# Decoder layer on one core: another order at the seam between cross attention and feed-forward, and the last normalisation of x on ScalarE for three batches

## The chip, the core and the metric

The kernel runs on 1 core of a Trainium2 chip. A time is the device time of one execution in microseconds (us). TensorE (PE in the profile) multiplies matrices and transposes, VectorE (DVE), ScalarE (ACT) and GpSimd (POOL) work on elements, SyncE (SP) issues transfers. Each engine takes its instructions in program order and waits on semaphores. Results of TensorE are in PSUM, eight banks of 128 x 512 fp32; everything else is in SBUF.

## What is computed

One decoder layer with normalisation behind each part, on x of 8 x 256 x 512 in fp32:

```
x = layernorm(x + self_attention(x))          # 16 heads of 128, rotary, causal product, signed softmax
x = layernorm(x + cross_attention(x, ctx))    # 16 heads of 32, masked keys,
                                              # layernorm with gamma and beta, residual scale inside
x = layernorm(x + ffn(x))                     # quantised linear 512 -> 2048, gelu,
                                              # layernorm, quantised linear 2048 -> 512
```

The quantised linear layer scales each token's row by 127 / max|row|, rounds it to whole numbers, multiplies with weights rounded to -1, 0, 1, and scales back:

```
scale = 127 / clip(max|x|, 1e-5);  xq = clip(round(x * scale), -128, 127) / scale
```

## The kernel before

x lies in `acc` as 16 tiles of 128 tokens x 512, two tiles a batch. The program has three parts, which every engine runs one after the other: `self_attention`, `cross_attention` and `feed_forward`. The change touches the second and the third.

**Cross attention** runs over b = -1 to 7. Each engine has an `emit(b, par)` of four quarters i = 0 to 3 (`CH` = 4 chunks of four heads each); `LAST` is 7. In quarter i TensorE computes the scores of chunk i of batch b (`score`, into four banks), mixes the values of the chunk before (`mix`), computes the output of batch b-1 (`output`, one half of the tokens in quarter 1 and one in quarter 2, both into the bank `psO`) and a part of the projections of batch b+1 (`PARTS[i]`). VectorE clips the scores (`clip`), divides the mixed values by the sums (`norm`), adds the output's bias and takes its statistics (`take_y`). ScalarE takes the exponentials (`exps`), copies the projections out (`take_k`, `take_q`), and rounds the mixed values (`round_o`), whose remainder GpSimd makes (`split_o`); `output` needs both.

What follows the output of a batch is a chain across the engines: GpSimd takes the root (`root(1, b)`), ScalarE multiplies y by its factor and adds its shift (`scale_y`, four tiny operations and two of 128 x 512), GpSimd multiplies by gamma, adds beta and adds y to x (`finish_y`, six operations of 128 x 512), VectorE takes the statistics of the sum (`sum_statistics`), GpSimd the root (`root(2, b)`), VectorE normalises x (`x2_norm`, L1225) and takes its largest absolute value (`x2_max`, L1231). `scale_y(b-1)` and `finish_y(b-1)` are in quarter 3 of batch b; `x2_norm` and `x2_max` come one batch later. For batches 5 to 7 parts of this chain lie behind the last quarter; they are handed over in `tail` and called from the loop of the third part.

**Feed-forward** runs over t, one tile of 128 tokens each. VectorE makes the scales of the quantisation ahead of it (`scales(g)`, nine operations on a few columns each, L1653 to L1673, for tiles 0-7, 8-11 and 12-15); it makes reciprocals too, which TensorE transposes (`turn_recips`, L1585) and ScalarE copies out (`take_recips`, L1779), since they multiply the bias row in the matmul. GpSimd quantises tile t+3, a transfer transposes it. Then for tile t:

- TensorE: `up(t, f)` for four groups f (L1601, L1602), into the banks that held the scores; `down(t-3)` (L1613).
- ScalarE: two gelus (L1788), the square with its sum (L1797), then `round_h` (L1803) and `cut_h` (L1810) of tile t-1.
- VectorE: `mean(t)` (L1697) as soon as both gelus are there, `scale_gamma` (L1707), `take_y(t-3)` (L1741), `norm_h` (L1716) and `scale_h` (L1722).
- GpSimd: quantising (L1678, L1685), `bias_acc` (L1841), `root_h` (L1846, L1851), `scale_out`, `norm_y` (L1870).

The order on each engine is written out by hand; the pieces of `tail` are called at fixed t. The gelu waits for TensorE and, on ScalarE, for everything called before it. As an example ScalarE's loop, with L1330 to L1338 inside `scale_y`:

```
for t in range(TILES + 1):
    if live(t):
        gelu(t, 0)
        gelu(t, 1)
        square(t)
    if t == 0:
        tail["round_o"]()
    if live(t - 1):
        round_h(t - 1)
        cut_h(t - 1)
    if t == 3:
        tail["scale_y"]()
```

## Time and profile before

| what | value |
|---|---|
| median of 3 runs | 1491.19 us (1490.83 to 1493.47) |
| the profiled execution | 1493.26 us, its span 1491.5 us |
| TensorE busy | 1401.8 us, 94% |
| VectorE busy | 1208.9 us, 81% |
| ScalarE busy | 802.6 us, 54% |
| GpSimd busy | 671.2 us, 45% |
| mean granted clock of TensorE | 0.977 |

All times of the rows are us from the span's start. A row of the timeline gives the start, the duration, the engine, the line of the kernel, the operation, what it writes and reads, how many instructions are merged, and in brackets how long the engine had been idle and what released it. Cross attention ends and feed-forward begins near 1290 us. A row of the windows view gives the stretch, its length, the busy us (and instructions) of PE, PEld (weight loads), DVE, ACT and POOL, then the granted clock, the DMA share and GB/s. The granted clock is a share of 2.4 GHz. A row of the groups gives the forms, the count, busy us and mean ns of one, then the idle time before and its releaser.

### The profile page before, as it was taken

To read this page: it belongs to the slowest core of one execution; us is meant where nothing else is said; L and a number is where in the kernel's file an instruction comes from. 1 tells how busy PE (TensorE), PEld (TensorE's weight loads), DVE (VectorE), ACT (ScalarE), POOL (GpSimd) and SP (SyncE) were. 2 spreads that over 40 slices of the span, in tenths; PEclk is the share of its full clock that TensorE was granted. 3 is DMA by queue.
4 is the path that set the end of the run, shared out by engine and by line. 5 is a ranking of instruction groups with operands and counts; after the bars stand their busy time and mean duration, and the time that the engine had idled before them with its cause. 6 is when DMAs were issued, how large, how long until landed. Compare 5 with 4: busy or idle time off the path is not lost.

```text
span 1491.5 us, 25455 instructions
## 1 busy us (share of the span) xinstructions
PE 1401.8 (94%) x8597; PEld 1096.6 (74%) x8610; DVE 1208.9 (81%) x1997; ACT 802.6 (54%) x1798; POOL 671.2 (45%) x760
## 2 busy tenths in 40 slices
PE   8999999999999999999999999979999999788885
PEld 6888888888888888888888888767777777332232
DVE  6888878888888888878888888735788888899996
ACT  6444544444445444555455455445555555577784
POOL 6534334335244334443433433262244443659784
PEclk9999999999999999999999999989999999798998
DMA  7301101101011010021012111230000003124433
GB/s 268 115 15 43 58 1 43 56 16 42 28 43 43 29 43 15 15 71 58 32 48 82 38 49 43 71 113 30 16 15 16 14 0 140 52 39 76 95 82 92
DMA packets 73478, 79.95 MB, mean 54 GB/s; under 512 B 46102, under 2 KB 46614, under 8 KB 72988
## 3 DMA queue, kind: packets, MB, share of 16 engines
q1 hardware_dynamic: 73372, 78.73, 17.6%
q8 instruction: 43, 0.70, 0.2%
q14 instruction: 63, 0.52, 0.1%
HBM read 59.83 MB, written 8.40 MB: 46 GB/s over the span
## 4 chain that ended last, share of the span: by engine, by line
PE 51%; DVE 29%; issue 10%; POOL 5%; ACT 3%; DMA 1%; DVEq 1%; POOLq 0%; SPq 0%
PE psum L344 10%; PE psum L346 9%; PE psum L345 9%; DVE rope_b L543 6%; PE psum L992 4%; PE psum L994 3%; PE psum L993 3%; DVE total_e L556 3%; DVE p L552 3%; PE psum L388 3%; DVE acc L586 3%; DVE s L524 2%; PE psum L409 2%; PE psum L1060 2%; DVE rope_a L543 2%
## 5 line engine op out<-in xcount | busy, mean ns | idle before, releaser
L776 POOL TENSOR_TENSOR qk<-rope_a,rope_b 128x512 f32<-128x512 f32 x128 | 176.7, 1381 | 550.9 <-DVE rope_b L543 550.9
L344 PE MATMUL psum<-x_hi,w_hi 128*128 128x512 f32 x512 | 210.3, 411 | 2.2 <-DVE x_lo L484 2.2
L346 PE MATMUL psum<-x_hi,w_lo 128*128 128x512 f32 x512 | 201.3, 393 | 0.0
L345 PE MATMUL psum<-x_lo,w_hi 128*128 128x512 f32 x512 | 200.5, 392 | 0.0
L543 DVE SCALAR_TENSOR_TENSOR rope_b<-psum,qk_bias,sin 64x512 f32<-64x512 f32 x256 | 192.0, 750 | 3.7
L642 ACT ACTIVATE e<-s 128x384 f32<-128x384 f32 x128 | 66.3, 518 | 230.0 <-DVE s L524 230.0
L524 DVE SCALAR_TENSOR_TENSOR s<-psum,tri 128x384 f32<-128x384 f32 x128 | 70.7, 553 | 120.6 <-PE psum L388 120.5
L344 PE MATMUL psum<-w_hi,x_hi 128*128 128x256 f32 x512 | 147.5, 288 | 1.2 <-DVE v L566 1.2
L345 PE MATMUL psum<-w_lo,x_hi 128*128 128x256 f32 x512 | 144.7, 283 | 0.0
L346 PE MATMUL psum<-w_hi,x_lo 128*128 128x256 f32 x512 | 144.6, 282 | 0.0
L656 ACT ACTIVATE e<-p 128x128 f32<-128x128 f32 x128 | 39.3, 307 | 186.3 <-DVE p L552 186.3
L344 PE MATMUL psum<-w_hi,z_hi 128*128 128x512 f32 x256 | 109.9, 429 | 17.7 <-DVE acc L586 15.0
L783 POOL TENSOR_TENSOR p<-p,inv 128x128 f32<-128x128 f32 (+1 forms) x256 | 121.7, 507 | 8.7 <-DVE inv L560 8.7
L552 DVE TENSOR_TENSOR p<-e,sgn 128x384 f32<-128x384 f32 x128 | 120.0, 977 | 1.4 <-ACT e L649 0.4
L1346 ACT ACTIVATE xe<-xe,mask_now 128x1024 f32<-128x1024 f32 x64 | 78.9, 1238 | 74.2 <-DVE xe L1140 74.2
L346 PEld LDWEIGHTS psum<-x_hi,w_lo 128*128 128x128 f32 x512 | 96.7, 189 | 21.9
L543 DVE SCALAR_TENSOR_TENSOR rope_a<-psum,qk_bias,cos 128x512 f32<-128x512 f32 x128 | 95.4, 745 | 20.2 <-PE psum L346 18.9
L344 PEld LDWEIGHTS psum<-x_hi,w_hi 128*128 128x128 f32 x512 | 97.0, 189 | 19.9 <-DVE x_lo L484 1.6
L345 PEld LDWEIGHTS psum<-x_lo,w_hi 128*128 128x128 f32 x512 | 97.3, 190 | 17.6
L346 PE MATMUL psum<-w_hi,z_lo 128*128 128x512 f32 x256 | 100.7, 393 | 0.0
L345 PE MATMUL psum<-w_lo,z_hi 128*128 128x512 f32 x256 | 100.6, 393 | 0.0
L344 PEld LDWEIGHTS psum<-w_hi,x_hi 128*128 128x128 f32 x512 | 97.2, 190 | 2.8 <-DVE v L566 1.7
(187 smaller groups left out, 3793.8 us busy)
## 6 DMA issues: line engine op xcount, KB each, us to landing
stage<-w_self_dram SPq DMA_DIRECT2D x64, 256.0 KB, 2.8
w_raw<-w_ffn_dram SPq DMA_DIRECT2D x32, 512.0 KB, 3.6
acc<-x_dram SPq DMA_DIRECT2D x4, 1024.0 KB, 5.8
w_signs<-w_sign SPq DMA_DIRECT2D x16, 256.0 KB, 2.1
c_raw<-ctxT_dram SPq DMA_DIRECT2D x8, 512.0 KB, 3.5
xstage<-w_cross_dram SPq DMA_DIRECT2D x16, 256.0 KB, 3.0
w<-w_signs SPq DMA_DIRECT2D x2, 2048.0 KB, 12.1
out_dram<-yb SPq DMA_DIRECT2D x16, 256.0 KB, 2.2
```

Source lines behind the costliest of these rows:

```text
L344: pe.matmul(ps, ah, bh, start=n == 0, stop=False)
L345: pe.matmul(ps, ah, bl, start=False, stop=False)
L346: last = pe.matmul(ps, al, bh, start=False, stop=n == len(pairs) - 1)
L388: pe.matmul(psS[b][:, P:LW], q[:, b * S + P:(b + 1) * S], kk[:, b * S:(b + 1) * S], start=True, stop=True).then_inc(scores, 1)
L524: nc.vector.scalar_tensor_tensor(s[:, b, :], psS[b][:, 0:LW], SELF_SCALE, tri[:], ALU.mult, ALU.mult).then_inc(s_ready, 1)
L543: last = nc.vector.scalar_tensor_tensor(dst[o, which, :].rearrange("p (b s) -> p b s", b=2), ps[i, :].rearrange("p (b s) -> p b s", b=2), ...
L552: nc.vector.tensor_tensor(p[:, b, :], e[:, b, :], sgn[:, b, :], ALU.mult).then_inc(p_ready, 1)
L642: nc.scalar.activation(e[:, b, :], s[:, b, :], ACT.Abs)
L776: nc.gpsimd.tensor_tensor(qk[:, k % 2, which, :], rope_a[:, which, :], rope_b[:, which, :], ALU.add).then_inc(qk_ready, 1)
L783: last = nc.gpsimd.tensor_tensor(p[:, b, cols], p[:, b, cols], inv[:, b, rows:rows + 1].broadcast_to([P, n]), ALU.mult)
L992: pe.matmul(ps, ah, bh, start=n == 0, stop=False)
L1346: nc.scalar.activation(part, part, ACT.Exp, scale=mask_now[:, par, kt, 0:1], bias=mask_now[:, par, kt, 1:2]).then_inc(e_ready, 1)
```

## The change

- In every batch, `scale_y` on ScalarE and `finish_y` on GpSimd move from quarter 3 of the next batch to quarter 0 of the one after it: ahead of the first exponential there, and behind `split_o`.
- In batch 7, `output` of batch 6 moves from quarters 1 and 2 to quarters 2 and 3, and there ahead of `mix`; `take_y` follows it, behind `norm`, and the statistics of batch 5's sum come in quarter 3.
- `scales(0)` moves from quarter 2 to quarter 1 of batch 6. The first two `turn_recips` move from the head of feed-forward into quarter 2 of batch 7, the first two `take_recips` into quarter 3, ahead of its exponentials.
- `x2_norm` of batches 5, 6 and 7 is no longer done by VectorE. A new `late_norm` on ScalarE makes a factor and a shift for each tile and computes factor times value plus shift: three tiny operations and two of 128 x 512 a batch. It stands behind `cut_h` of t = 0, 3 and 5; `x2_max` of these batches stays on VectorE, at t = 1, 4 and 6.
- `scales(1)` moves from ahead of t = 0 to t = 1, `sum_statistics(6)` from t = 1 to t = 2. `scale_y(6)` and `finish_y(6)` are now in the tail, on ScalarE at t = 0 and on GpSimd at t = 1; the roots move with them.

```diff
@@ -888,8 +888,8 @@
         rstd_s = sb("rstd_s", [P, 2])
-        less = sb("less", [P, 2, 2])
-        shift = sb("shift", [P, 2, 2])
+        less = sb("less", [P, 3, 2])
+        shift = sb("shift", [P, 3, 2])
         less_rs = sb("less_rs", [P, 1])
@@ -935,6 +935,7 @@
         last_step = sem("last_step")
+        x2_shifted = sem("x2_shifted")
@@ -1099,12 +1100,18 @@
                     pb, pc = before(b, i)
+                    if isinstance(b, int) and b == LAST and i > 1:
+                        output(b - 1, 1 - par, i - 2)
                     if live(pb):
...
                         turn_x(b + 1, 1)
-                    if i in (1, 2) and live(b, 1):
+                    if isinstance(b, int) and b == LAST:
+                        if i == 2:
+                            ahead["turn_recips"](pe, 0)
+                            ahead["turn_recips"](pe, 1)
+                    elif i in (1, 2) and live(b, 1):
                         output(b - 1, 1 - par, i - 1)
@@ -1252,9 +1259,18 @@
                             x1_statistics(b + 1)
+                    if isinstance(b, int) and b == LAST:
+                        if i > 1:
+                            take_y(b - 1, 1 - par, i - 2)
+                        if i == 3:
+                            sum_statistics(b - 2)
+                        continue
                     if i == 1:
...
                             take_y(b - 1, 1 - par, 0)
+                        if isinstance(b, int) and b == LAST - 1:
+                            ahead["consts"](dve)
+                            ahead["scales"](dve, 0)
                         if live(b + 1):
@@ -1262,9 +1278,6 @@
                             sum_statistics(b - 2)
-                        if isinstance(b, int) and b == B - 2:
-                            ahead["consts"](dve)
-                            ahead["scales"](dve, 0)
                     if i == 3 and live(b, 2):
@@ -1272,7 +1285,7 @@
                         sum_statistics=lambda: sum_statistics(LAST - 1),
-                        x2=lambda b: (x2_norm(b), x2_max(b)))
+                        x2_max=x2_max)
@@ -1338,6 +1351,20 @@
+            def late_norm(b):
+                n = b - (B - 3)
+                act.wait_ge(rooted[2], b + 1)
+                nc.scalar.activation(less[:, 2, :], rstd[:, 2, :], ACT.Identity, scale=-1.0).then_inc(x2_shifted, 1)
+                act.wait_ge(x2_shifted, n * 3 + 1)
+                for j in range(2):
+                    nc.scalar.activation(shift[:, 2, j:j + 1], mv[:, 2, j, 0:1], ACT.Identity, scale=less[:, 2, j:j + 1]
+                                         ).then_inc(x2_shifted, 1)
+                act.wait_ge(x2_shifted, n * 3 + 3)
+                for j in range(2):
+                    tile = acc[:, tile_at(b, j), :]
+                    nc.scalar.activation(tile, tile, ACT.Identity, scale=rstd[:, 2, j:j + 1],
+                                         bias=shift[:, 2, j:j + 1]).then_inc(x2_ready, 1)
+
             def exps(b, par, c, kt):
@@ -1353,8 +1380,11 @@
                 for i in range(CH):
-                    if i == 3 and live(b, 1):
-                        scale_y(b - 1, 1 - par)
+                    if i == 0 and live(b, 2):
+                        scale_y(b - 2, par)
+                    if i == 3 and isinstance(b, int) and b == LAST:
+                        ahead["take_recips"](act, 0)
+                        ahead["take_recips"](act, 1)
                     if live(b):
@@ -1391,7 +1421,7 @@
                 emit(b, b % 2)
-            tail.update(round_o=lambda: round_o(LAST, LPAR, CH - 1), scale_y=lambda: scale_y(LAST, LPAR))
+            tail.update(round_o=lambda: round_o(LAST, LPAR, CH - 1), scale_y=lambda b: scale_y(b, b % 2), late_norm=late_norm)
@@ -1445,7 +1475,7 @@
                 for i in range(CH):
-                    if i == 3 and live(b, 2):
+                    if i == 3 and live(b, 2) and not (isinstance(b, int) and b == LAST):
                         root(2, b - 2, (x2_ready, (b - 2) * 2))
@@ -1455,8 +1485,8 @@
                         split_o(pb, par if i else 1 - par, pc)
-                    if i == 3 and live(b, 1):
-                        finish_y(b - 1, 1 - par)
+                    if i == 0 and live(b, 2):
+                        finish_y(b - 2, par)
                     if i == 2:
@@ -1467,7 +1497,7 @@
             bodies(pool, emit)
-            tail.update(split_o=lambda: split_o(LAST, LPAR, CH - 1), finish_y=lambda: finish_y(LAST, LPAR),
+            tail.update(split_o=lambda: split_o(LAST, LPAR, CH - 1), finish_y=lambda b: finish_y(b, b % 2),
                         root_y=lambda: root(1, LAST, (scaled, LAST * 2)),
@@ -1578,13 +1608,6 @@
         def tensor(pe):
-            def turn_recips(j):
-                pe.wait_ge(s["r_split"], 3 * part_of(4 * j) + 3)
-                ps = psR[:, (j % 2) * 256:(j % 2 + 1) * 256].bitcast(BF16)
-                for i in range(4):
-                    last = pe.transpose(ps[0:6, i * P:(i + 1) * P], recips[:, 4 * j + i, :], ident_b[:])
-                last.then_inc(s["r_turned"], 1)
-
             def up(t, f):
@@ -1614,16 +1637,12 @@
             tail = env["tail"]
-            pe.wait_ge(s["fconsts"], 1)
-            pe.wait_ge(env["shared_sems"]["kq_out"], B * 8)
-            turn_recips(0)
-            turn_recips(1)
             pe.wait_ge(env["shared_sems"]["clipped"], TILES * 4)
...
                 if t == 6:
-                    turn_recips(2)
+                    turn_recips(pe, 2)
                 if t == 9:
-                    turn_recips(3)
+                    turn_recips(pe, 3)
                 for f in range(4):
@@ -1685,7 +1704,23 @@
-        env["ahead"].update(consts=consts, scales=scales,
+        def turn_recips(pe, j):
+            pe.wait_ge(s["r_split"], 3 * part_of(4 * j) + 3)
+            if j == 0:
+                pe.wait_ge(s["fconsts"], 1)
+                pe.wait_ge(env["shared_sems"]["kq_out"], B * 8)
+            ps = psR[:, (j % 2) * 256:(j % 2 + 1) * 256].bitcast(BF16)
+            for i in range(4):
+                last = pe.transpose(ps[0:6, i * P:(i + 1) * P], recips[:, 4 * j + i, :], ident_b[:])
+            last.then_inc(s["r_turned"], 1)
+
+        def take_recips(act, j):
+            act.wait_ge(s["r_turned"], max(j, 1) + 1)
+            nc.scalar.copy(rT[:, 4 * j:4 * j + 4, :].rearrange("p t n -> p (t n)"),
+                           psR[:, (j % 2) * 256:(j % 2 + 1) * 256].bitcast(BF16)[0:6, :]
+                           ).then_inc(s["rT_ready"], 1)
+
+        env["ahead"].update(consts=consts, scales=scales, turn_recips=turn_recips, take_recips=take_recips,
                             quantise_x=lambda pool, t: (round_x(pool, t), cut_x(pool, t)))
@@ -1748,7 +1783,6 @@
             tail = env["tail"]
-            scales(dve, 1)
             for t in range(TILES + 3):
@@ -1756,30 +1790,25 @@
                 if t == 1:
-                    tail["sum_statistics"]()
+                    tail["x2_max"](B - 3)
+                    scales(dve, 1)
                 if t == 2:
...
                     tail["take_y"](1)
+                    tail["sum_statistics"]()
                 if live(t - 3):
                     take_y(t - 3)
-                if t == 3:
-                    tail["x2"](B - 2)
                 if t == 4:
+                    tail["x2_max"](B - 2)
                     tail["finish"]()
                 if t == 6:
-                    tail["x2"](B - 1)
+                    tail["x2_max"](B - 1)
                     scales(dve, 2)
...
         def scalar(act):
-            def take_recips(j):
-                act.wait_ge(s["r_turned"], max(j, 1) + 1)
-                nc.scalar.copy(rT[:, 4 * j:4 * j + 4, :].rearrange("p t n -> p (t n)"),
-                               psR[:, (j % 2) * 256:(j % 2 + 1) * 256].bitcast(BF16)[0:6, :]
-                               ).then_inc(s["rT_ready"], 1)
-
             def gelu(t, half):
@@ -1811,9 +1840,6 @@
             tail = env["tail"]
-            act.wait_ge(s["fconsts"], 1)
-            take_recips(0)
-            take_recips(1)
             for t in range(TILES + 1):
@@ -1824,12 +1850,18 @@
                     cut_h(t - 1)
+                if t == 0:
+                    tail["scale_y"](B - 2)
+                    tail["late_norm"](B - 3)
                 if t == 3:
-                    tail["scale_y"]()
+                    tail["scale_y"](B - 1)
+                    tail["late_norm"](B - 2)
+                if t == 5:
+                    tail["late_norm"](B - 1)
                 if t == 6:
-                    take_recips(2)
+                    take_recips(act, 2)
                 if t == 9:
-                    take_recips(3)
+                    take_recips(act, 3)
@@ -1880,12 +1912,14 @@
                     tail["split_o"]()
+                    tail["root_sum"](B - 3)
                 if t == 1:
-                    tail["root_sum"](B - 2)
+                    tail["finish_y"](B - 2)
                 if t == 2:
                     tail["root_y"]()
+                    tail["root_sum"](B - 2)
                 if t == 3:
-                    tail["finish_y"]()
+                    tail["finish_y"](B - 1)
                 if t == 4:
```

## Rows read from the trace of the kernel before

**Rows 1.** Windows view, one stretch of the tail: busy us per engine, granted clock, DMA.

```profile
1390.00:1420.00 30.00, 25.42 (x94) 8.60 (x97) 28.18 (x30) 26.39 (x26) 27.30 (x31) 0.89 0.42 93
```

**Rows 2.** Timeline, ScalarE, batches 4 and 5: start, duration, instruction [idle before, releaser].

```profile
1184.44 0.29 ACT L1330 ACTIVATE rstd_s<-rstd,rs 128x2 f32<-128x2 f32 x1
...
1186.89 1.23 ACT L1346 ACTIVATE xe<-xe,mask_now 128x1024 f32<-128x1024 f32 x1
...
1193.61 1.25 ACT L1346 ACTIVATE xe<-xe,mask_now 128x1024 f32<-128x1024 f32 x1 [2.15 <-DVE xe L1140]
```

**Rows 3.** Timeline, TensorE: waits in the loop, in batch 6 and in the seam.

```profile
1188.53 0.39 PE L992 MATMUL psum<-x_hi,xw_hi 128*128 128x256 f32 x1 [0.48 <-ACT qT L1302]
...
1262.71 0.39 PE L992 MATMUL psum<-x_hi,xw_hi 128*128 128x256 f32 x1 [0.59 <-ACT qT L1302]
...
1286.30 0.61 PE L1585 MATMUL psum<-ident_b,recips 128*6 128x128 bf16 x8
...
1293.60 1.49 PE L1601 MATMUL psum<-w,xT 128*128 128x512 bf16 x3 [6.68 <-ACT rT L1779]
```

**Rows 4.** Timeline, TensorE: four matmuls of `up`, tile 0 and tile 1.

```profile
1297.90 1.89 PE L1601 MATMUL psum<-w,xT 128*128 128x512 bf16 x4
...
1306.69 1.04 PE L1601 MATMUL psum<-w,xT 128*128 128x512 bf16 x4
```

**Rows 5.** Timeline, GpSimd: `split_o` and `finish_y` in the seam and behind it.

```profile
1273.79 0.73 POOL L1408 TENSOR_TENSOR o_lo<-o,o_hi 128x256 fp32r<-128x256 f32 x1
...
1293.50 1.26 POOL L1429 TENSOR_TENSOR y<-y,gamma 128x512 f32<-128x512 f32 x1
...
1300.21 1.26 POOL L1434 TENSOR_TENSOR acc<-acc,y 128x512 f32<-128x512 f32 x1
...
1309.20 2.33 POOL L1408 TENSOR_TENSOR o_lo<-o,o_hi 128x256 fp32r<-128x256 f32 x1 [1.95 <-ACT o_hi L1352]
```

**Rows 6.** Timeline, VectorE: first and last of `scales(0)`, then of `scales(1)`.

```profile
1258.11 0.16 DVE L1653 TENSOR_SCALAR fsmall<-xmax 128x8 f32<-128x8 f32 x1
...
1259.72 0.18 DVE L1673 CAST recips<-fsmall 128x8 bf16<-128x8 f32 x1
...
1294.18 0.61 DVE L1653 TENSOR_SCALAR fsmall<-xmax 128x4 f32<-128x4 f32 x1
...
1300.13 0.17 DVE L1673 CAST recips<-fsmall 128x4 bf16<-128x4 f32 x1
```

**Rows 7.** Timeline, VectorE: start of `mean(t)` for tiles 0 to 4 and 7.

```profile
1303.95 0.21 DVE L1697 TENSOR_SCALAR fsmall<-fsmall 128x1 f32<-128x1 f32 x1 [3.65 <-ACT h L1788]
...
1313.57 0.20 DVE L1697 TENSOR_SCALAR fsmall<-fsmall 128x1 f32<-128x1 f32 x1
...
1323.76 0.21 DVE L1697 TENSOR_SCALAR fsmall<-fsmall 128x1 f32<-128x1 f32 x1 [0.65 <-ACT h L1788]
...
1334.94 0.21 DVE L1697 TENSOR_SCALAR fsmall<-fsmall 128x1 f32<-128x1 f32 x1 [0.27 <-issue]
...
1346.11 0.21 DVE L1697 TENSOR_SCALAR fsmall<-fsmall 128x1 f32<-128x1 f32 x1
...
1386.78 0.21 DVE L1697 TENSOR_SCALAR fsmall<-fsmall 128x1 f32<-128x1 f32 x1
```

**Rows 8.** Groups by line and form, seam and tail: shapes, count, busy us, mean ns, idle.

```profile
L1788 ACT ACTIVATE h<-psum,fsmall 128x1024 f32<-128x1024 f32 x32 | 35.2, 1100 | 9.0 <-PE psum L1602 9.0
...
L1803 ACT ACTIVATE hn<-hn,rnd,fsmall 128x2048 f32<-128x2048 f32 x16 | 33.3, 2081 | 2.9 <-DVE fsmall L1732 2.9
...
L1797 ACT ACTIVATE fspare<-h,fsmall 128x2048 f32<-128x2048 f32 x16 | 32.1, 2003 | 30.5 <-DVE fsmall L1697 30.5
...
L1810 ACT ACTIVATE hq<-hn,nrnd 128x2048 bf16<-128x2048 f32 x16 | 32.0, 2002 | 0.5
...
L1225 DVE TENSOR_SCALAR acc<-acc,mv,rstd 128x512 f32<-128x512 f32 x4 | 1.9, 527 | 0.0
...
L1231 DVE TENSOR_REDUCE xmax<-acc 128x1 f32<-128x512 f32 x4 | 2.5, 678 | 0.0
```

## The prediction, made before the changed kernel was run

> **What bounds the kernel now.** I read the slices of the page first: TensorE is at nine tenths until the last quarter of the span, where VectorE takes over. Then I looked at the stretches by window. In the tail VectorE is busy 28.18 of 30 us, while GpSimd has 27.30, TensorE 25.42 and ScalarE 26.39 [rows 1]. So there are two regimes and a seam. Up to batch 7 of the cross attention time is what TensorE's stream takes plus its few waits; in the tail it is VectorE's in-order stream plus its waits. For the tail I therefore use one clock mark per tile: the start of `mean(t)` on VectorE, L1697. The time from one mark to the next is what a tile costs.
>
> **The loop: `scale_y` and `finish_y` a quarter batch later.** Now `scale_y` stands ahead of the fourth pair of exponentials on ScalarE and takes from 1184.44 to 1186.89, 2.45 us [rows 2]. Behind it waits `take_q(1)`, and behind that TensorE's `project_q(3)`, 0.48 us in the batch shown [rows 3]. The new place is ahead of the first exponential of the next batch, where ScalarE is idle 2.15 us before it [rows 2]. The 2.45 us do not quite fit: that exponential comes 0.3 us later, of which I pass 0.1 us on to `project_v` through `take_k(0)`. Gain 0.4 us a batch, 5 batches (1 to 5): 2.0 us. Bounds: nothing (the wait only moves) and 5 x 0.6 = 3.0 us. `finish_y` is 8 us of GpSimd work; what is behind it there is the root for x1, which ScalarE wants about 1 us after I see it finished; so I cost this at nothing, and at up to 1 us a batch if GpSimd is held up.
>
> **The seam.** In batch 6 the nine small operations of `scales(0)`, 1258.11 to 1259.90, leave the place ahead of the last `clip` [rows 6] for one where VectorE waits for TensorE anyway. The wait of 0.59 us ahead of batch 6's `project_q(3)` [rows 3] should go. In batch 7, GpSimd's `split_o` comes only at 1273.79 because `finish_y(5)` is ahead of it [rows 5]; in the new order it precedes `finish_y`, and the outputs of batch 6 follow the scores instead of holding them. Laying the same instructions out in the new order gives the last mixing matmuls of the seam an end at 1285.1 to 1286.4 (the late end if one group still runs at the low clock), against 1286.30 now, when `turn_recips` starts [rows 3]. So the reordering itself is worth little: `output(6,1)` now waits until `take_y(6,0)` has emptied the one bank that both outputs use. The large term is what follows. TensorE now stands 6.68 us until ScalarE has copied the turned reciprocals, and starts the first `up` at 1293.60 [rows 3]. In the new order the reciprocals are turned two quarters earlier and copied near 1281, and the last `clip`, which `up` needs too, ends near 1284. So `up(0)` starts at about 1285.8, 7.8 us sooner. It also runs without that idle stretch ahead of it: a group of four matmuls takes 1.89 us at 1.2 GHz now and 1.04 us a tile later [rows 4], about 4.2 us for the four groups with their bias matmuls. Of this I take off 0.8 us, since the last exponentials, `round_o` and the table load of ScalarE end only near 1289.2. `mean(0)` comes 7.8 + 4.2 - 0.8 = 11.2 us sooner, at 1292.7 instead of 1303.95 [rows 7]. Bounds: 7.0 us (low clock stays) and 12 us.
>
> **The tail gives it back.** What left the seam is now in the tail, at places where a tile waits for it.
>
> Tile 0 to 1 takes 9.62 us now [rows 7]. In the new order ScalarE does, between the square of tile 0 and the first gelu of tile 1, `round_o`, `scale_y(6)` and `late_norm(5)`. From `mean(0)` to the end of that `round_o` there are 5.25 us (`split_o`, which it releases, starts at 1309.20 [rows 5]); then 2.45 us of `scale_y`; then the factor of `late_norm(5)`, which GpSimd makes behind a `split_o` that took 2.33 us here [rows 5], held off by VectorE's long operation; I put 0.6 us of waiting for it. `late_norm` costs like `scale_y` without one small operation, 2.35 us; no row shows it, so 2.0 to 3.0. Then the two gelus, 2 x 1.10 plus reading their sums, 2.5 us [rows 8]. Sum 13.2 us, with hand-overs 13.5: 3.9 us lost.
>
> Tiles 1 to 3 take 21.37 us now [rows 7], 0.65 us of it idle. Added on VectorE are `x2_max(5)`, 2 x 0.6 = 1.2 us [rows 8], and `scales(1)`. The latter costs 1.8 us when alone and 6.1 us, 1294.18 to 1300.30, when GpSimd runs `finish_y(6)`, 1293.50 to 1301.47, at the same time [rows 5, 6]; in the trace it is off the path, ahead of VectorE's wait for the first gelu. The new order puts the same two side by side again, and now on the path: `finish_y(6)` starts behind `root_h(1)`, some 3.3 us after `mean(1)`, and `scales(1)` 3.8 us after it. I take 6.1, with 1.8 as the other end. `sum_statistics(6)` only moves from tile 1 to tile 2. Sum 21.37 - 0.65 + 1.2 + 6.1 = 28.0: 6.6 us lost.
>
> This is a place where a rule can be set beside the rows. The Trainium skill, "SBUF — State Buffer", section "Who interferes with whom", says that VectorE and GpSimd share a pair of ports that whoever comes first holds for its whole instruction. By it the sum stays at 6.1 us, and the idle ScalarE could not lessen it.
>
> Tiles 3 to 4 take 11.17 us now [rows 7], and this is already ScalarE's chain: square 2.0 and its sum 0.2, `round_h` 2.08, `cut_h` 2.0, `scale_y(7)` 2.45, two gelus 2.5 [rows 2, 8]. `late_norm(6)` is put into it: 2.35 us lost, whatever VectorE saves here by not running `x2_norm(6)`.
>
> Tiles 4 to 7 take 40.67 us now [rows 7]. `x2_max(6)` comes in (1.2), `x2_norm(7)` goes (2 x 0.5 [rows 8]), a wait of 0.7 us on GpSimd's root goes, `late_norm(7)` puts ScalarE level with VectorE before the gelu of tile 6. I sum it to 40.1: 0.6 us won. From tile 7 on the work is the same, and I count nothing.
>
> Together: -2.0 (loop) - 11.2 (seam) + 3.9 + 6.6 + 2.35 - 0.6 (tail) = -0.95 us. The profiled execution took 1493.26 us around a span of 1491.5, so 1492.3 for the like of it; it lies 2.07 us above the median of the three runs, 1491.19, and moved to that median the forecast is 1490.3 us. Its own range is 1487 to 1494. What a measurement of this kernel can tell from no change is about 0.2%, 3 us, so this is no change.
>
> **The rivals.** (A) `scales(1)` misses `finish_y(6)`, or threads between its six operations: 1.8 instead of 6.1 us, 4.3 us better, 1486.0. For it: GpSimd is held off by VectorE's long operations too [rows 5]. Against it: the two start half a microsecond apart by my layout. Chance 0.20.
>
> (B) ScalarE takes the three normalisations for nothing: its added 3.9 and 2.35 us do not reach VectorE, because the waits I lay out are shorter or the tile has slack I do not see. Then 1490.3 - 6.25 = 1484.0. For it: ScalarE is idle 3.6 of 30 us in the tail [rows 1]; against it, tile 3 to 4 has no slack at all by its rows. Chance 0.13. The Trainium skill, "Perfetto Trace Analysis", section "Optimizing Scalar/DVE Operations", speaks for B: where VectorE is saturated, moving work to ScalarE may pay. By that rule alone the tail would win the VectorE time of two pairs.
>
> (C) Slower: `up(0)` runs at the low clock in spite of its early start. TensorE has a gap of about 1.3 us ahead of `output(6,1)` and two short ones before; in the trace the low level followed 6.68 us of waiting [rows 3, 4]. If it holds through all four groups, 4.2 us are lost, 1494.5; it decides from about 4 us on, that is if all four groups run at it. Against it: the outputs and the mixing keep the array occupied for 5 us before. Chance 0.20. The Trainium skill, "TensorE: Matmul & The Clock Gate", section "What's actually happening", has the rule: "the default state is throttled, and activity releases the throttle."
>
> That the change would not do what it says, `up(0)` still waiting for reciprocals, I put with what is left, 0.05; they are ready 4 us early by my layout.
>
> **How the numbers follow.** Forecast 0.42, A 0.20, B 0.13, C 0.20, other 0.05. Faster by over 0.2% gets A and B and a little of the forecast's lower edge, 0.36; slower gets C and an edge, 0.23; within 0.2% the rest, 0.41. The range of 8 in 10 goes from B, 1484, to C with a loop that gains nothing, 1497.
>
> **What would show it.** Right: no wait over 1 us ahead of the first `up`, at a granted clock near 1; `mean(0)` some 13 us sooner than before and `mean(3)` hardly sooner at all; `scales(1)` taking about 6 us beside `finish_y(6)`; VectorE idle some 4 us ahead of `mean(1)` and of `mean(4)`. Wrong: `mean(7)` clearly sooner (A or B, told apart by `scales(1)` and by the idle before `mean(1)`), or 1.89 us groups in the first `up` (C). A tail whose tiles after the seventh pass at another pace than now would overthrow the sum as well.

## The result and the profile after

| kernel | median | runs | ratio to the kernel before on the same chip, 95% interval |
|---|---|---|---|
| before, beside the change | 1492.81 us (1490.67 to 1494.82) | 10 | |
| the change | 1488.33 us (1486.93 to 1489.57) | 10 | 0.9970 [0.9962, 0.9979] |
| the change, a second time | 1489.68 us (1487.54 to 1490.21) | 12 | 0.9977 [0.9969, 0.9986] |

The change gains 0.23 to 0.30%, and both intervals lie below 1. The forecast was 1490.3 us and no change that can be told. The time lies in the range; the small gain was not forecast.

The timeline of the changed kernel, VectorE, has the starts of `mean(t)` for tiles 0 to 4 and 7 that answer [rows 7]:

```profile
1285.92 0.21 DVE L1732 TENSOR_SCALAR fsmall<-fsmall 128x1 f32<-128x1 f32 x1
...
1299.96 0.21 DVE L1732 TENSOR_SCALAR fsmall<-fsmall 128x1 f32<-128x1 f32 x1 [2.38 <-ACT h L1817]
...
1315.99 0.21 DVE L1732 TENSOR_SCALAR fsmall<-fsmall 128x1 f32<-128x1 f32 x1
...
1328.66 0.21 DVE L1732 TENSOR_SCALAR fsmall<-fsmall 128x1 f32<-128x1 f32 x1
...
1341.84 0.21 DVE L1732 TENSOR_SCALAR fsmall<-fsmall 128x1 f32<-128x1 f32 x1 [3.78 <-ACT h L1817]
...
1381.88 0.21 DVE L1732 TENSOR_SCALAR fsmall<-fsmall 128x1 f32<-128x1 f32 x1
```

`mean(0)` is 18.0 us sooner than in [rows 7], `mean(4)` 4.3, `mean(7)` 4.9. In each of these differences 2.5 us arose ahead of batch 1 and are not in the second profile of the change, as its section below shows. Most of what the seam wins, the tail gives back. TensorE in the seam, timeline of the changed kernel, against [rows 3, 4]:

```profile
1271.47 0.61 PE L1714 MATMUL psum<-ident_b,recips 128*6 128x128 bf16 x8
...
1274.59 0.51 PE L993 MATMUL psum<-xw_hi,o_hi 128*128 128x512 f32 x1 [1.43 <-DVE y L1201]
...
1279.43 1.04 PE L1624 MATMUL psum<-w,xT 128*128 128x512 bf16 x4
```

The reciprocals are turned 8 us ahead of the first `up`, which starts without a wait and at 1.04 us a group. The wait of 6.68 us and the groups of 1.89 us are gone. The one wait of over 1 us that batch 7 has left ahead of it, 1.43 us, is that of an output for the bank that `take_y(6,0)` empties.

To see where the time comes from over several kernels, the table below measures pieces between marks that all of them have: the first `score` of batches 1, 6 and 7, and `mean(t)`. All entries are us of one profiled execution each.

| kernel | batches 1 to 5, each | batch 6 | `score(7,0)` to `mean(0)` | tile 0 to 1 | 1 to 3 | 3 to 4 | 4 to 9 | `score(7,0)` to `mean(9)` |
|---|---|---|---|---|---|---|---|---|
| before | 37.03 | 37.15 | 39.61 | 9.62 | 21.37 | 11.17 | 59.89 | 141.66 |
| the change | 36.35 | 36.34 | 28.36 | 14.04 | 28.70 | 13.18 | 59.01 | 143.29 |
| the change again | 36.36 | 36.31 | 28.37 | 14.02 | 28.70 | 13.17 | 57.87 | 142.13 |
| loop back | 37.04 | 36.29 | 28.46 | 14.03 | 28.70 | 13.18 | 57.91 | 142.28 |
| loop alone | 36.35 | 37.16 | 38.69 | 9.81 | 22.92 | 11.17 | 59.89 | 142.48 |
| `scale_y` back | 37.04 | 36.30 | 28.37 | 14.04 | 28.70 | 13.18 | 57.92 | 142.21 |
| reciprocals late | 36.35 | 36.30 | 37.17 | 12.74 | 28.71 | 13.17 | 57.86 | 149.65 |
| `scales(1)` apart | 36.37 | 36.31 | 28.36 | 14.03 | 23.85 | 13.17 | 58.66 | 138.07 |
| norm on VectorE | 36.36 | 36.32 | 28.35 | 11.56 | 29.37 | 11.02 | 62.03 | 142.33 |
| both of these | 36.35 | 36.35 | 28.38 | 11.58 | 24.17 | 12.26 | 62.19 | 138.58 |
| tail spread out | 36.35 | 36.32 | 28.36 | 11.58 | 23.97 | 14.23 | 64.27 | 142.41 |
| norm in the gaps | 36.35 | 36.34 | 28.36 | 11.55 | 23.94 | 12.27 | 59.44 | 135.55 |

The last column already speaks: from `score(7,0)` on, the change is no faster than before.

### The profile page after: what moved, and what is told of

Same layout as the page of the kernel before. It is cut to its first block, busy times and chain, and to the rows that moved or that the text cites. A ratio compares the mean times of both kernels' runs of the same rounds, so it can differ in the third digit from the quotient of the medians.

```text
span 1486.6 us, 25475 instructions
## 1 busy us (share of the span) xinstructions
PE 1399.1 (94%) x8610; PEld 1093.4 (74%) x8610; DVE 1211.5 (81%) x1991; ACT 808.4 (54%) x1813; POOL 673.4 (45%) x760
## 4 chain that ended last, share of the span: by engine, by line
PE 51%; DVE 29%; issue 10%; POOL 5%; ACT 2%; DMA 1%; DVEq 1%; SPq 0%; POOLq 0%; ACTq 0%
PE psum L344 10%; PE psum L346 9%; PE psum L345 9%; DVE rope_b L543 6%; PE psum L993 4%; PE psum L994 3%; PE psum L995 3%; DVE total_e L556 3%; DVE acc L586 3%; DVE p L552 3%; PE psum L388 3%; DVE s L524 2%; PE psum L1061 2%; PE psum L409 2%; DVE rope_a L543 2%
## 6 DMA issues: line engine op xcount, KB each, us to landing
w<-w_signs SPq DMA_DIRECT2D x2, 2048.0 KB, 12.1
```

## The experiments

Each edit is against the changed kernel unless it says otherwise.

### The loop: taken out, alone, and only `scale_y`

Loop back: `scale_y` and `finish_y` of batches 0 to 5 return to quarter 3; seam and tail stay changed.

```diff
-                    if i == 0 and live(b, 2):
-                        scale_y(b - 2, par)
+                    if i == 3 and live(b, 1) and b != LAST:
+                        scale_y(b - 1, 1 - par)
...
-                    if i == 0 and live(b, 2):
-                        finish_y(b - 2, par)
+                    if i == 3 and live(b, 1) and not (isinstance(b, int) and b == LAST):
+                        finish_y(b - 1, 1 - par)
```

> The changed kernel with scale_y and finish_y of batches 0 to 5 back in quarter 3 of the next batch; the seam and the tail as changed. If the move is worth what the two traces show, 0.62 to 0.8 us a batch, the batches of the loop are 37.0 us again and the time is 4 us more than the changed kernel's: about 1492. If what the traces differ by there is chance from one execution to the next, it stays at 1488 to 1489.

Measured: 1492.79 us (1490.55 to 1495.00), ratio 1.0000 [0.9992, 1.0009]. Without the loop's move the rest of the change is worth nothing.

Loop alone: the kernel before, with the same move and nothing else.

```diff
-                    if i == 3 and live(b, 1):
+                    if i == 0 and live(b, 2):
+                        scale_y(b - 2, par)
+                    if i == 3 and isinstance(b, int) and b == LAST:
                         scale_y(b - 1, 1 - par)
...
-                    if i == 3 and live(b, 1):
+                    if i == 0 and live(b, 2):
+                        finish_y(b - 2, par)
+                    if i == 3 and isinstance(b, int) and b == LAST:
                         finish_y(b - 1, 1 - par)
```

> The kernel before with one part of the change: scale_y and finish_y of batches 0 to 5 a quarter later; batch 6's stay where they are, and seam and tail are those of before. Theory (the loop is the whole gain, seam and tail cancel): the period of batches 1 to 6 is 36.3 us instead of 37.0 and the time 4 us under before, 1488 to 1489, as the whole change. Rival (the order of the seam must be changed too, since batch 7 now has batch 5's scale_y and finish_y besides batch 6's): from score(7,0) to mean(0) 2 us or more longer than before's 39.6, time 1490 to 1492.

Measured: 1489.05 us (1485.76 to 1490.78), ratio 0.9974 [0.9965, 0.9983], as much as the whole change. `score(7,0)` to `mean(0)` did not become longer (38.69 against 39.61), so the rival fell. Batch 6 missed the theory's 36.3 and stayed at 37.16. In the two runs of this section that have `scale_y` in its old place and `scales(0)` in its new one, batch 6 takes 36.3, so there it is the place of `scales(0)` that counts.

`scale_y` back: of the two moves only that of `finish_y` stays.

```diff
-                    if i == 0 and live(b, 2):
-                        scale_y(b - 2, par)
+                    if i == 3 and live(b, 1) and b != LAST:
+                        scale_y(b - 1, 1 - par)
```

> From the changed kernel: only scale_y of batches 0 to 5 back ahead of the fourth pair of exponentials of the batch before; finish_y stays a quarter later. Theory (scale_y ahead of take_q holds TensorE's project_q(3)): the period of a batch is 37.0 us again, time 1492.5. Rival (GpSimd's finish_y ahead of the root for x1 was what held the batch): the period stays 36.3 and the time 1488.

Measured: 1492.72 us (1489.95 to 1494.42), ratio 0.9998 [0.9989, 1.0007], period 37.04. TensorE ahead of `project_q(3)` in its timeline has the wait of [rows 3] again:

```profile
1186.04 0.28 PE L995 MATMUL psum<-x_hi,xw_lo 128*128 128x256 f32 x1
1186.80 0.39 PE L993 MATMUL psum<-x_hi,xw_hi 128*128 128x256 f32 x1 [0.48 <-ACT qT L1315]
1187.02 0.28 PE L994 MATMUL psum<-x_lo,xw_hi 128*128 128x256 f32 x1
1187.14 0.28 PE L995 MATMUL psum<-x_hi,xw_lo 128*128 128x256 f32 x1
```

and the changed kernel at the same place has none:

```profile
1181.48 0.28 PE L993 MATMUL psum<-x_hi,xw_hi 128*128 128x256 f32 x1
...
1184.60 0.28 PE L995 MATMUL psum<-x_hi,xw_lo 128*128 128x256 f32 x1
1184.81 1.15 PE L1061 MATMUL psum<-qT,kT 32*128 32x256 f32 x16
```

So `scale_y`, not `finish_y`, held the batch. The rows also show why a wait of 0.48 us gives back 0.74, the difference of 37.04 and the 36.30 of batches 1 and 2 in the change. The bracket counts from the end of the matmul before, 0.28 us after its start; but the next matmul normally starts 0.12 us after the one before it (1187.02, 1187.14). From start to start across the wait it is 0.76 us (1186.04, 1186.80), 0.64 more than usual. And the first matmul behind the wait takes 0.22 us to the next start (1186.80, 1187.02), 0.10 more.

### The seam: reciprocals late

The outputs stay behind the scores, but the reciprocals are turned and copied at the head of feed-forward again.

```diff
-                        if i == 2:
-                            ahead["turn_recips"](pe, 0)
-                            ahead["turn_recips"](pe, 1)
...
-                        ahead["take_recips"](act, 0)
-                        ahead["take_recips"](act, 1)
...
+            turn_recips(pe, 0)
+            turn_recips(pe, 1)
             pe.wait_ge(env["shared_sems"]["clipped"], TILES * 4)
...
+            take_recips(act, 0)
+            take_recips(act, 1)
             for t in range(TILES + 1):
```

> The changed kernel with the first turn_recips and take_recips back at the head of feed-forward, all else as changed. TensorE waits 4 to 5 us ahead of the first up. If the clock matters as I summed it, the four groups of up(0) take 1.89 us for four matmuls, mean(0) comes some 8 us later, and the time is about 1496. If the clock stays up, 4 us later: 1492. If the tail has slack there, 1488 to 1489.

Measured: 1495.89 us (1490.85 to 1498.68), ratio 1.0017 [1.0004, 1.0030]. TensorE in its timeline:

```profile
1281.53 0.61 PE L1709 MATMUL psum<-ident_b,recips 128*6 128x128 bf16 x8
1285.17 1.33 PE L1617 MATMUL psum<-w,xT 128*128 128x512 bf16 x4 [3.03 <-ACT rT L1714]
1286.44 0.60 PE L1618 MATMUL psum<-bias_rows,rT 6*128 6x512 bf16 x1
1286.97 1.89 PE L1617 MATMUL psum<-w,xT 128*128 128x512 bf16 x4
```

The windows view, with the granted clock in the third column from the right, gives this stretch of the run

```profile
1288.00:1291.00 3.00, 3.00 (x8) 0.53 (x5) 0.00 (x0) 1.20 (x2) 2.91 (x4) 0.50 0.22 44
```

and the first groups of the changed kernel

```profile
1280.00:1285.00 5.00, 5.00 (x27) 1.58 (x28) 4.80 (x11) 3.15 (x5) 1.33 (x2) 1.00 0.00 0
```

Here the wait is 3.03 us, not the 4 to 5 expected and not 6.68, and still the clock falls behind it: the first group takes 1.33 us, the three others 1.89 each at a granted clock of 0.50 of 2.4 GHz, 1.2 GHz. `mean(0)` comes 37.17 us after `score(7,0)`, 8.81 more than in the change: 5.09 is the later start of `up(0)` (26.96 against 21.87), 3.72 the clock and what hangs on it. This is what rival C described, at a place where the change avoids it. By the Trainium skill, "TensorE: Matmul & The Clock Gate", section "What's actually happening", the clock is throttled unless activity releases it; the two rows agree.

### The tail: two sides of one trade

`scales(1)` apart: `x2_max(5)` and `scales(1)` from tile 1 to tile 3 of VectorE.

```diff
-                if t == 1:
-                    tail["x2_max"](B - 3)
-                    scales(dve, 1)
...
+                if t == 3:
+                    tail["x2_max"](B - 3)
+                    scales(dve, 1)
```

> The changed kernel with x2_max(5) and scales(1) moved from tile 1 to tile 3 on VectorE, where it waits 3.8 us for ScalarE. If the side by side of scales(1) and finish_y(6) is what tiles 1 to 3 pay for, scales(1) falls from 6.2 us to 2 to 3, tiles 1 to 3 go from 28.7 to about 21.5 us, tile 3 to 4 stays at 13.2, and the time is 6 to 7 us under the changed kernel's 1488.3: about 1482. If the tail has other waits just behind (GpSimd's root, ScalarE's gelu), under 2 us are left of it: 1487 or more.

Measured: 1486.27 us (1482.58 to 1488.76), ratio 0.9956 [0.9940, 0.9972]. Between the marks it is 5.2 us less than in the first profile of the change (143.29 to 138.07), 4.1 less than in the second; by the ratios it lies 2 to 3 us under the change. The time is between the two expectations, nearer the rival's; tile 1 to 3, which the theory was about, is 4.85 us shorter, where it had some 7. Part of what the marks win is lost behind the last of them: from `mean(15)` to the end this run takes 29.57 us, the change 27.88. In its profile the very last `down` is at the low clock (0.50 from 1475 to 1478 us), in the change the one before it (5.15 us). TensorE's timeline has the last `down` of this run

```profile
1473.73 5.30 PE L1636 MATMUL psum<-w,hT 128*128 128x512 bf16 x16 [3.45 <-DMA hT<-hq]
```

and that of the changed kernel

```profile
1476.60 3.61 PE L1636 MATMUL psum<-w,hT 128*128 128x512 bf16 x16 [1.90 <-DMA hT<-hq]
```

The run "both of these" below ends like this one (29.57 us), all others like the change. What tiles 1 to 3 pay for shows in the changed kernel, in VectorE's timeline,

```profile
1303.78 0.73 DVE L1672 TENSOR_SCALAR fsmall<-xmax 128x4 f32<-128x4 f32 x1
1304.55 0.18 DVE L1675 RECIPROCAL fsmall<-fsmall 128x4 f32<-128x4 f32 x1
1304.64 1.22 DVE L1676 TENSOR_SCALAR fsmall<-fsmall,w_mean 128x4 f32<-128x4 f32 x1
...
1309.87 0.17 DVE L1692 CAST recips<-fsmall 128x4 bf16<-128x4 f32 x1
1309.95 3.42 DVE L1751 SCALAR_TENSOR_TENSOR hn<-hn,fsmall,beta 128x2048 f32<-128x2048 f32 x1
```

and GpSimd's of the same kernel

```profile
1303.22 1.27 POOL L1459 TENSOR_TENSOR y<-y,gamma 128x512 f32<-128x512 f32 x1
1304.57 1.27 POOL L1461 TENSOR_TENSOR y<-y,beta 128x512 f32<-128x512 f32 x1
...
1309.96 1.26 POOL L1464 TENSOR_TENSOR acc<-acc,y 128x512 f32<-128x512 f32 x1
```

Each held operation ends where an operation of `finish_y` ends (1303.78 + 0.73 = 1304.51 against 1303.22 + 1.27 = 1304.49; 1305.86 against 1305.84). In this run the nine operations, VectorE's timeline, are

```profile
1331.78 0.17 DVE L1672 TENSOR_SCALAR fsmall<-xmax 128x4 f32<-128x4 f32 x1
...
1333.35 0.17 DVE L1692 CAST recips<-fsmall 128x4 bf16<-128x4 f32 x1
```

They take 1.7 us instead of 6.3. The Trainium skill, "SBUF — State Buffer", section "Who interferes with whom", says that VectorE in a mode that uses both of its pairs of ports contends with GpSimd: whoever issues first gets the shared pair for the whole instruction, and the other is blocked. The ends of the held operations agree with that; which mode they were in no row shows.

Norm on VectorE: the last normalisation of batches 5 to 7 is `x2_norm` again, and ScalarE has no `late_norm`.

```diff
-                    tail["x2_max"](B - 3)
+                    tail["x2"](B - 3)
...
-                    tail["late_norm"](B - 3)
...
-                    tail["late_norm"](B - 2)
...
-                    tail["late_norm"](B - 1)
```

> The changed kernel with x2_norm of batches 5 to 7 on VectorE again (in one piece with x2_max) and without late_norm; order otherwise as changed. If late_norm on ScalarE costs more than it saves, tile 0 to 1 goes from 14.0 to about 11.7 us, tile 3 to 4 from 13.2 to about 11, against 0.9 us more on VectorE at three tiles: about 2 us under the changed kernel, 1486. If ScalarE takes it for nothing, VectorE's 2.7 us come on top: 1490 to 1491.

Measured: 1489.30 us (1487.48 to 1490.95), ratio 0.9978 [0.9968, 0.9988], the same as the change and between the two expectations. Tiles 0 to 1 and 3 to 4 are 2.5 and 2.2 us shorter, as the first of them had it. Tiles 4 to 9 take 4.2 us more than in the second profile of the change (2.4 of it at tile 4 to 5, 1.6 at 6 to 7), tiles 1 to 3 another 0.7. VectorE at tile 4 in its timeline:

```profile
1341.17 3.08 DVE L1742 SCALAR_TENSOR_TENSOR hn<-h,fsmall,gamma 128x2048 f32<-128x2048 f32 x1
...
1345.77 1.27 DVE L1232 TENSOR_SCALAR acc<-acc,mv,rstd 128x512 f32<-128x512 f32 x2
1346.96 1.26 DVE L1238 TENSOR_REDUCE xmax<-acc 128x1 f32<-128x512 f32 x2
...
1348.94 1.57 DVE L1214 TENSOR_TENSOR y<-y,beta 128x512 f32<-128x512 f32 x1
```

The two `x2_norm` operations add 1.2 us from start to start, little more than the 2 x 0.53 of [rows 8]. One operation of `finish_last` takes 1.57 us, where its neighbours of the same size take 0.69, and `scale_gamma(4)` takes 3.08 us, where the change has 2.35. What ScalarE's chain loses at tiles 0 and 3, VectorE loses later.

Both of these edits together; at tile 1 only the normalisation stays:

```diff
                 if t == 1:
-                    tail["x2_max"](B - 3)
-                    scales(dve, 1)
+                    tail["x2_norm"](B - 3)
...
+                if t == 3:
+                    tail["x2_max"](B - 3)
+                    scales(dve, 1)
...
-                    tail["late_norm"](B - 3)
```

> From the changed kernel: scales(1) and x2_max(5) at tile 3 as before in these runs, and in addition the last normalisation of x of batches 5 to 7 on VectorE again instead of late_norm on ScalarE. Theory (late_norm lengthens ScalarE's chain at tiles 0 and 3 by 2.4 us each and spares VectorE two times 0.5 us a batch plus waits, so it is worth about nothing): within 1 us of the run with scales(1) alone moved, 1486 to 1487. Rival (the normalisation on ScalarE is a gain once scales(1) is out of the way): 3 us or more above it, 1489 or more.

Measured: 1485.15 us (1481.66 to 1488.01), ratio 0.9946 [0.9931, 0.9962]. Its interval overlaps that of `scales(1)` apart, and the marks differ by 0.5 us (138.58, 138.07): where `late_norm` stands in the change it is worth about nothing.

Tail spread out: additions of VectorE at tiles 2, 3, 5, 7, `late_norm` at ScalarE's tiles 2, 4, 6; two of GpSimd's roots come one tile later.

```diff
-                if t == 1:
-                    tail["x2_max"](B - 3)
-                    scales(dve, 1)
...
-                    tail["sum_statistics"]()
...
-                if t == 4:
+                if t == 3:
+                    tail["x2_max"](B - 3)
+                    scales(dve, 1)
+                    tail["sum_statistics"]()
+                if t == 5:
                     tail["x2_max"](B - 2)
                     tail["finish"]()
```

> From the changed kernel: x2_max(5) with scales(1), and sum_statistics(6), all at tile 3 of VectorE; late_norm(5), (6), (7) on ScalarE at tiles 2, 4, 6 (were 0, 3, 5), finish_last at tile 5, scales(2) at tile 7. Theory (the tail loses where an addition falls on the engine that is the bound of that tile, and nothing where it falls on the other): tile 0 to 1 takes 11.7 us instead of 14.0, 1 to 2 as in the run with scales(1) alone moved, 9.3, 2 to 3 about 11.7 instead of 14.5, 3 to 4 about 14 instead of 13.2; all in all 4 us under the run with scales(1) alone moved, so about 1482. Rival (VectorE's own work is the floor of the tail and only moves): 1486, mean(7) of the profile no sooner after score(7,0) than 119 us.

Measured: 1488.72 us (1487.49 to 1492.24), ratio 0.9980 [0.9971, 0.9989]. The theory held at tiles 0 to 1 (11.58) and 1 to 2 (9.43) and failed behind them: tile 2 to 3 stayed at 14.54, and 4 to 9 became 5.6 us longer than with `scales(1)` alone moved. VectorE's timeline shows two waits for GpSimd's root of tiles 2 and 4:

```profile
1317.25 2.35 DVE L1751 SCALAR_TENSOR_TENSOR hn<-hn,fsmall,beta 128x2048 f32<-128x2048 f32 x1 [2.87 <-POOL fsmall L1884]
...
1346.10 2.35 DVE L1751 SCALAR_TENSOR_TENSOR hn<-hn,fsmall,beta 128x2048 f32<-128x2048 f32 x1 [5.39 <-POOL fsmall L1884]
```

GpSimd reaches the root of tile 4 only behind `finish_y`, `norm_y` and the quantising of a later tile, in its timeline:

```profile
1337.10 3.15 POOL L1464 TENSOR_TENSOR acc<-acc,y 128x512 f32<-128x512 f32 x1
...
1343.88 1.26 POOL L1874 TENSOR_TENSOR acc<-acc,b 128x512 f32<-128x512 f32 x1
...
1345.51 0.55 POOL L1884 TENSOR_TENSOR fsmall<-fsmall 128x1 f32<-128x1 f32 x1
```

With `scales(1)` alone moved, `sum_statistics(6)` stands in the first of these waits, of which 0.94 us is left there, and `x2_max(6)` with `finish_last` fills the second whole; they cost VectorE little. I had moved them out of their cover. Tiles 4 to 6 lose 2.9 of the 5.6 us. The other 2.7 come at tiles 6 to 9, where `x2_max(7)` and `scales(2)` now stand at tile 7: tile 6 to 7 became 2.2 us shorter, 7 to 8 5.7 us longer, 8 to 9 0.8 us shorter. The time is even above the rival's 1486, but its reason, VectorE's own work as the floor, did not show: VectorE stood idle, and `mean(7)` came 118.5 us behind `score(7,0)`, a little ahead of the rival's 119.

Norm in the gaps: the order on VectorE and GpSimd as with `scales(1)` apart, and two of the three `late_norm` on ScalarE between the gelus and the square of tiles 2 and 4.

```diff
                     gelu(t, 0)
                     gelu(t, 1)
+                    if t == 2:
+                        tail["late_norm"](B - 3)
+                    if t == 4:
+                        tail["late_norm"](B - 2)
                     square(t)
...
-                    tail["late_norm"](B - 3)
...
-                    tail["late_norm"](B - 2)
```

> From the changed kernel: x2_max(5) and scales(1) at tile 3 of VectorE, and late_norm(5) and late_norm(6) on ScalarE moved from the ends of tiles 0 and 3 to the short idle ahead of the squares of tiles 2 and 4; the order on VectorE and GpSimd is that of the run with scales(1) alone moved. Theory (late_norm costs its 2.35 us only where ScalarE's chain ends the tile): tile 0 to 1 takes 11.6 us instead of 14.0, tile 3 to 4 about 12.3 instead of 13.2, the others as with scales(1) alone moved; 3 us under that run, about 1483. Rival (GpSimd's roots, which wait for the delayed squares, then end VectorE's waits at tiles 2 and 4): 1485 to 1487, and mean(2) to mean(3) or mean(4) to mean(5) longer by 1 to 2.4 us.

Measured: 1483.05 us (1482.58 to 1483.48), ratio 0.9937 [0.9924, 0.9951], the lowest ratio of all, and the time that the theory had. Its interval overlaps those of the two runs with ratios of 0.9956 and 0.9946, and 1.7 us of its lead over `scales(1)` apart is the end of that run's profile, so what the place is worth rests on the marks. ScalarE at tile 2 in its timeline:

```profile
1308.01 0.20 ACT L1357 ACTIVATE less<-rstd 128x2 f32<-128x2 f32 x1
...
1310.18 1.99 ACT L1826 ACTIVATE fspare<-h,fsmall 128x2048 f32<-128x2048 f32 x1
...
1323.77 2.00 ACT L1826 ACTIVATE fspare<-h,fsmall 128x2048 f32<-128x2048 f32 x1 [5.30 <-DVE fsmall L1732]
```

The square comes 0.9 us later behind `mean(2)` (1309.01) than with `scales(1)` apart, 1.17 against 0.25, and ScalarE still idles 5.30 us before the next; VectorE's wait for the root stayed at 0.93. Tile 0 to 1 is 2.5 us shorter, 3 to 4 0.9, and of the rival 0.8 us came true at tile 4 to 5 (16.36 against 15.55). The Trainium skill, "Perfetto Trace Analysis", section "Optimizing Scalar/DVE Operations", says that offloading a saturated VectorE may pay. Against the run with both edits above, where VectorE does the work (138.58), it paid 0.5 us at the ends of tiles 0 and 3 (138.07) and 3.0 us in this place (135.55).

### The change again

> The changed kernel again, for a second profile and for its time beside the three others on the same chip. If what the first profile shows at batch 0 (quarter 2 to 3 in 8.57 us, 9.6 to 9.8 in every other trace) and at tile 6 to 7 (14.53 us, 13.4 in three others) was chance, both take the other value here; the marks from mean(0) to mean(6), counted from score(7,0), agree within 0.3 us. Time 1488 to 1489. Rival (both belong to the change): the same two values again.

The rival fell: the same program gave the other value at both places. The marks from `mean(0)` to `mean(6)` agree within 0.03 us; the time, 1489.68 us, is a little above what was expected. Quarter 2 to 3 of batch 0 took 9.8 us here, and `score(1,0)` came at 1042.19 (1039.48 in the first profile, 1042.02 before), so 2.5 us of the first profile's lead can't be counted for the change. The short quarter came again in the profile of the loop alone (8.57 us) and in none of the three that have `scale_y` in its old place; whether the move makes it more frequent stays open. Tile 6 to 7 took 13.40 us instead of 14.53. VectorE and GpSimd meet there; in the first profile of the change their timelines have

```profile
1375.81 3.45 DVE L1751 SCALAR_TENSOR_TENSOR hn<-hn,fsmall,beta 128x2048 f32<-128x2048 f32 x1
...
1375.85 1.26 POOL L1873 TENSOR_TENSOR acc<-acc,b 128x512 f32<-128x512 f32 x1
```

and in the second

```profile
1378.51 2.34 DVE L1751 SCALAR_TENSOR_TENSOR hn<-hn,fsmall,beta 128x2048 f32<-128x2048 f32 x1
...
1378.56 3.42 POOL L1873 TENSOR_TENSOR acc<-acc,b 128x512 f32<-128x512 f32 x1
```

## Why the prediction was right in its mechanism and off in size

The direction of the sum was right, its size was not. That the time came out within 2 us of the forecast is in part luck: the forecast takes its 0.95 us off 1491.19, the median of three runs, while ten runs beside the change have a median of 1492.81. From there it would have been 1491.9 against the 1488.33 measured.

The prediction's terms, and the same terms between the marks of the table (us, changed kernel less kernel before):

| term | predicted | first profile | second profile |
|---|---|---|---|
| loop, batches 1 to 5 | -2.0 | -3.4 | -3.4 |
| seam, with batch 6's wait | -11.2 | -12.1 | -12.1 |
| tile 0 to 1 | +3.9 | +4.4 | +4.4 |
| tiles 1 to 3 | +6.6 | +7.3 | +7.3 |
| tile 3 to 4 | +2.35 | +2.0 | +2.0 |
| tiles 4 to 9 | -0.6 | -0.9 | -2.0 |
| sum | -0.95 | -2.6 | -3.7 |

**The loop** was mis-sized, and this is the term that decided between no change and a small gain: 0.4 us a batch against 0.68 measured. I took the bracket of 0.48 us for what the wait costs; start to start it is 0.74, the same in each of the five batches. What comes back through `take_k(0)`, 0.1 us by my sum, is 0.05 on the mean: 0.11 in batch 3 (from `score(3,0)` to `score(3,1)` 8.86 against 8.75) and nothing in batches 1 and 2. My upper bound, 0.6 a batch, was below the truth. The step's mechanism is shown by putting `scale_y` back, and that the move of `finish_y` by itself neither costs nor gains by leaving it moved there.

**The seam** went by its steps. `up(0)` starts 21.87 us behind `score(7,0)`, 29.26 before; with batch 6's 0.8 that is 8.2 us sooner against 7.8 predicted. The clock was worth 3.9 us (`up(0)` to `mean(0)` 6.49 against 10.35) instead of 4.2, and the 0.8 I took off for ScalarE was not needed: its table load and gelu stood ready. That the reordering by itself is worth little holds: with the reciprocals late, they are turned 23.3 us behind `score(7,0)`, where it was 22.0 before.

**Tile 0 to 1.** ScalarE's chain in the timeline of the change:

```profile
1291.08 0.29 ACT L1343 ACTIVATE rstd_s<-rstd,rs 128x2 f32<-128x2 f32 x1
...
1295.47 0.20 ACT L1357 ACTIVATE less<-rstd 128x2 f32<-128x2 f32 x1 [1.84 <-POOL rstd L1450]
...
1297.65 1.09 ACT L1817 ACTIVATE h<-psum,fsmall 128x1024 f32<-128x1024 f32 x1
```

`round_o` ends 5.25 us behind `mean(0)` and `scale_y` takes 2.5, as predicted; the wait for GpSimd's root is 1.84 instead of 0.6, because that tiny operation takes 2.75 us beside VectorE's `norm_h(0)`:

```profile
1292.68 2.75 POOL L1450 TENSOR_TENSOR rstd<-guard,m_half 128x2 f32<-128x2 f32 x1
```

`late_norm` takes 2.2 us to the next start (2.35 predicted). VectorE's idle ahead of `mean(1)` is 2.38, not some 4.

**Tiles 1 to 3.** `scales(1)` took 6.3 us beside `finish_y(6)`, predicted 6.1. Not foreseen: `norm_h(1)` behind it is held too, 3.42 us. Rival A would have been worth 4 to 5 us, as the run with `scales(1)` apart shows; it did not come about.

**Tiles 3 to 4** went as predicted, with VectorE idle 3.78 us ahead of `mean(4)`. **Tiles 4 to 9**: -0.6 was good for the first profile only; the other runs with `late_norm(7)` and VectorE's order unchanged give 57.9, 2.0 below before. From `mean(9)` to `mean(15)` the change takes 57.9 us, 57.6 before.

**Rivals.** B fell: `late_norm` costs its full time at tiles 0 and 3, and taking it away there brings 2.5 and 2.2 us. C fell for the change and was produced by making the reciprocals late. `mean(7)` came 4.9 us sooner, which the prediction named as a sign of A or B. It is neither: 2.5 us arose ahead of batch 1 and 4.2 in batches 1 to 6, and counted from `score(7,0)` `mean(7)` is 1.9 us later than before in the first profile and 0.7 in the second.

## What to carry to other kernels

- A wait is worth its start-to-start gap against an undisturbed neighbour, not its bracket, and in a loop the difference is multiplied. Here the loop by itself is worth as much as the whole change.
- Cutting a stall at a seam is worth only what the work taken out of it does not cost where it is put: 12 us were won and 12 to 13 given back. Price the new place by the chain that ends there, and look whether something there stands still already.
- An addition that stands in a wait for another engine cost little here; moved to a "less loaded" place it uncovered the wait. Move the piece that lies on the bound of its tile, and leave the order of the others.

## What was not expected of the hardware

Where VectorE's `norm_h(6)` and GpSimd's `bias_acc` of 128 x 512 start 0.04 to 0.05 us apart, VectorE a little ahead in both records, either can be the one that is held: 3.45 and 1.26 us in one execution of the same program, 2.34 and 3.42 in the other. One microsecond of the span hangs on it. And the low clock followed shorter waits than the 6.68 us of [rows 3]. With the reciprocals late it followed 3.03 us ahead of `up(0)`, and 1.86 us ahead of `output(6,1)`, in the windows of that run

```profile
1276.00:1278.00 2.00, 2.00 (x6) 1.56 (x5) 2.00 (x4) 0.72 (x1) 1.36 (x3) 0.50 0.33 67
```

while in the changed kernel, with 1.43 us of waiting at the same output, the stretch has 1.00:

```profile
1275.00:1280.00 5.00, 5.00 (x47) 3.06 (x46) 3.11 (x6) 2.70 (x3) 1.72 (x3) 1.00 0.27 56
```

All nine profiles that have this wait at 1.43 or 1.44 us show no low clock from `score(7,0)` to `mean(0)`. The kernel before had its low level once in batch 7 too (0.50 from 1270.5 to 1273.5 us). Ahead of it its timeline, TensorE, has waits of 1.51 and 0.93 us, with 1.15 us of work between them:

```profile
1268.85 1.15 PE L1060 MATMUL psum<-qT,kT 32*128 32x256 f32 x16 [1.51 <-DVE xe L1140]
1270.93 1.93 PE L1072 MATMUL psum<-xe,xv 128*32 128x256 f32 x16 [0.93 <-issue]
```

The second row's 16 matmuls take 1.07 us in the changed kernel. So rival C's gap of 1.3 us was not far from waits that the low clock had followed; what decides besides their length these rows do not show.
